# Second PSUM bank for the first tiles' first product, an earlier first LoRA product, column-wise first pass, and GpSimd's power ahead of its gathers

## The diff under test

Odd tiles below 4 put their first product into `qt_ps`, so that TensorE waits for the output before the last one instead of the last one, up to tile 4. The first LoRA product is issued after the transposes of the second of the four chunks of the first matrix; VectorE makes its factor ahead of the last chunk's sum, and ScalarE fills the factors' right side after two chunks. ScalarE turns the first tile's high part (`turned_high(0)`) after rounding the first column of the first matrix, and the first tile's first pass waits for one column at a time. VectorE's work on the second matrix's weights moves: the last two chunks' raster to the place ahead of the first matrix's low parts, the second chunk's rounding into step 0, the fourth chunk's into step 2; ScalarE's last scaling stands behind the low part. GpSimd's step begins with the power; the factors' gather stands between `lifted` and `q`, the base gather behind `q`, and both take up a tile one step earlier.

```diff
@@ -186,7 +186,11 @@
-        FIRST, LAST = -5, TILES + 3 + LAG
+        FIRST, LAST = -6, TILES + 3 + LAG
+        def first_bank(t):
+            return qt_ps if t % 2 == 1 and t < 2 + LAG else y_ps
@@ -231,8 +235,7 @@
             pool.wait_ge(consts_ready, 3)
             pool.wait_ge(ids_ready, 1)
-            def step(i):
-                t = i + 5
+            def gather_factors(t):
                 if exists(t):
                     pr = t // 2
@@ -240,13 +243,16 @@
                     pool.indirect_dma_start(a_rows[pr % 2][:, t % 2, :], None, lora_a,
                                             bass.IndirectOffsetOnAxis(ap=ids[:, t:t + 1], axis=0))\
                         .then_inc(a_landed[pr % 2], 16)
-                t = i + 4
+            def gather_base(t):
                 if exists(t):
                     wait(pool, h0_ready, t - 3)
                     pool.indirect_dma_start(base[t % 4][:], None, embed,
                                             bass.IndirectOffsetOnAxis(ap=ids[:, t:t + 1], axis=0))\
                         .then_inc(base_landed[t % 4], 16)
+            def step(i):
                 if i % 2 == 1 and exists(i + 3):
                     pr = (i + 3) // 2
                     wait(pool, a_landed[pr % 2], 32 * (pr // 2 + 1))
@@ -266,10 +272,14 @@
                 if exists(t):
                     wait(pool, raster_ready, t + 1)
                     pool.tensor_tensor(lifted[:], v[:], raster[:], ALU.subtract).then_inc(lifted_ready, 1)
+                gather_factors(i + 6)
+                t = i - 1
+                if exists(t):
                     wait(pool, lifted_ready, t + 1)
                     wait(pool, qt_turned, t + 1 - DEEP)
                     pool.tensor_tensor(q[t % DEEP][:], lifted[:], raster[:], ALU.add).then_inc(q_ready, 1)
+                gather_base(i + 5)
             for i in range(FIRST, LAST + 1):
                 step(i)
@@ -298,6 +308,12 @@
                                               scale=wf_scale[:, o * KC + b:o * KC + b + 1])
                     last.then_inc(wf_deq_ready, 1)
+            def turned_high(t):
+                wait(act, ht_ready, t + 1)
+                wait(act, y_ready, t - 1)
+                act.activation(hi_t[t % 2][:].rearrange("p c t -> p (c t)"), ht_ps[:], ACT.Copy).then_inc(hi_ready, 1)
             def split_weight(places):
                 for n in places:
                     c = FFN_ORDER[n]
@@ -330,10 +346,8 @@
                     wait(act, var_ready, i)
                     act.activation(junk[:], h0[t % 4][:], ACT.Square, bias=sum0[t % 2][:], scale=-float(D),
                                    accum_out=ssq[i % 2][:, 0:1]).then_inc(ssq0_ready, 1)
-                    wait(act, ht_ready, t + 1)
-                    wait(act, y_ready, t - 1)
-                    act.activation(hi_t[t % 2][:].rearrange("p c t -> p (c t)"), ht_ps[:], ACT.Copy).then_inc(hi_ready, 1)
+                    if t > 0:
+                        turned_high(t)
                 t = i - 1
                 if exists(t):
                     wait(act, cen_ready, t + 1)
@@ -351,8 +365,6 @@
                     scale_weight(range(1))
                 if i == 1:
                     scale_weight(range(1, 3))
-                if i == 2:
-                    scale_weight(range(3, KC))
                 if i == 4:
                     split_weight(range(KC // 2, KC))
                 t = i + 1
@@ -360,6 +372,8 @@
                     wait(act, rest_ready, t + 1)
                     wait(act, y_ready, t - 1)
                     act.activation(lo_t[t % 2][:].rearrange("p c t -> p (c t)"), ht_ps[:], ACT.Copy).then_inc(lo_ready, 1)
+                if i == 2:
+                    scale_weight(range(3, KC))
                 if i == 3:
                     split_weight(range(KC // 2))
                 t = i - 2 - LAG
@@ -370,6 +384,11 @@
                         act.activation(ffn_ps[t % 2][s][:], ffn_ps[t % 2][s][:], ACT.Copy, scale=ratio[t % DEEP][:, s:s + 1])\
                            .then_inc(scaled[s], 1)
+            def round_first(columns):
+                for c in columns:
+                    act.wait_ge(wa_turned, c + 1)
+                    act.activation(wa_hi[:, c, :], turn_ps[c][:], ACT.Copy, scale=-1.0 / D).then_inc(wa_hi_ready, 1)
             def centre_weight(chunks):
                 for o in chunks:
                     act.wait_ge(wa_summed, o + 1)
@@ -378,15 +397,15 @@
             def before(i):
                 if i == -1:
-                    centre_weight(range(KC - 1))
+                    centre_weight(range(2))
                     act.wait_ge(lorab_lo, 1)
                     for u in range(2):
                         act.activation(lora_r[u][64:128, :], lora_bl[64:128, :], ACT.Copy, scale=of_tile[64:128, u:u + 1])\
                            .then_inc(lorab_ready, 1)
-                    centre_weight(range(KC - 1, KC))
-                    for c in range(KC):
-                        act.wait_ge(wa_turned, c + 1)
-                        act.activation(wa_hi[:, c, :], turn_ps[c][:], ACT.Copy, scale=-1.0 / D).then_inc(wa_hi_ready, 1)
+                    centre_weight(range(2, KC))
+                    round_first(range(1))
+                    turned_high(0)
+                    round_first(range(1, KC))
             for i in range(FIRST, LAST + 1):
                 before(i)
@@ -402,7 +421,9 @@
             def attention(t, part):
                 left, right = ((hi_t, wa_hi), (hi_t, wa_lo), (lo_t, wa_hi))[part]
                 for c in range(KC):
-                    last = pe.matmul(y_ps[:], left[t % 2][:, c, :], right[:, c, :],
+                    if t == 0 and part == 0:
+                        pe.wait_ge(wa_hi_ready, c + 1)
+                    last = pe.matmul(first_bank(t)[:], left[t % 2][:, c, :], right[:, c, :],
                                      start=(part == 0 and c == 0), stop=(part == 2 and c == KC - 1))
                 return last
@@ -417,6 +438,15 @@
                 wait(pe, h0_ready, 2 * pr)
                 wait(pe, a_rep_ready, pr + 1)
                 pe.transpose(lora_ps[:, 0:P], a_rep[:].rearrange("p s r -> p (s r)"), ident[:]).then_inc(at_turned, 1)
+            def lora(t):
+                if exists(t):
+                    wait(pe, h0_ready, t)
+                    wait(pe, at_ready, t // 2 + 1)
+                    if t == 0:
+                        pe.wait_ge(lorab_ready, 4)
+                    pe.matmul(lora_ps[:], a_t[:], lora_r[t % 2][:], start=True, stop=True).then_inc(lora_ready, 1)
             def turn_second(chunks):
                 for o in chunks:
@@ -445,11 +475,9 @@
             def step(i):
                 if exists(i):
-                    if i == 0:
-                        pe.wait_ge(wa_hi_ready, KC)
                     wait(pe, hi_ready, i + 1)
-                    wait(pe, h1_ready, i)
+                    wait(pe, h1_ready, i if i > 2 + LAG else i - 1)
                     attention(i, 0)
                 if i % 2 == 0 and 0 <= i <= 2 + LAG:
@@ -474,18 +502,14 @@
                     wait(pe, q_ready, t + 1)
                     wait(pe, qt_ready, t)
+                    if t == 0:
+                        pe.wait_ge(h1_ready, 2 + LAG)
                     for c in range(KC):
                         cs = slice(c * P, (c + 1) * P)
                         last = pe.matmul(qt_ps[:, cs], q[t % DEEP][:, cs], ident_b[:], start=True, stop=True)
                     last.then_inc(qt_turned, 1)
-                t = i + 2
-                if exists(t):
-                    wait(pe, h0_ready, t)
-                    wait(pe, at_ready, t // 2 + 1)
-                    if t == 0:
-                        pe.wait_ge(lorab_ready, 4)
-                    pe.matmul(lora_ps[:], a_t[:], lora_r[t % 2][:], start=True, stop=True).then_inc(lora_ready, 1)
+                if i != -2:
+                    lora(i + 2)
                 if exists(i):
                     wait(pe, lo_ready, i + 1)
                     attention(i, 2).then_inc(y_ready, 1)
@@ -516,6 +540,8 @@
                             last = turn(wa_in, o, c)
                             if o == KC - 1:
                                 last.then_inc(wa_turned, 1)
+                        if o == 1:
+                            lora(0)
             for i in range(FIRST, LAST + 1):
                 before(i)
@@ -570,6 +596,14 @@
                     dve.wait_ge(wf_t_ready, o + 1)
                     dve.tensor_tensor(wf_q[:, o, :], wf_raster[:, o, :], wf_t[:, o, :], ALU.subtract).then_inc(wf_q_ready, 1)
+            def split_factors(pr):
+                if exists(2 * pr):
+                    wait(dve, ahi_ready, pr + 1)
+                    wait(dve, lora_ready, 2 * pr)
+                    dve.scalar_tensor_tensor(out=a_t[:], in0=a_hi[:].bitcast(F32), scalar=minus_low[:, 1:2],
+                                             in1=lora_ps[:, 0:P], op0=ALU.mult, op1=ALU.add).then_inc(at_ready, 1)
```

(21 more changed lines are left out.)

## The computation

```python
def layernorm(x):
    return (x - mean(x)) / sqrt(var(x) + 1e-5)          # over the last axis

def quant_dequant(x):                                   # blocks of 128 elements
    s = max(abs(block)) / 448.0
    return float8_e4m3fn(block / s).astype(float32) * s

h = embed[x] + (lora_A[x] @ lora_B) * 2.0               # 8192 tokens, D = 512, rank 16
h = h + layernorm(h) @ (attn_W + attn_delta_W).T        # the first matrix, 512 x 512
h = h + quant_dequant(layernorm(h)) @ quant_dequant(ffn_W).T   # the second matrix
```

## Baseline

| what | value |
|---|---|
| median of 3 runs (lowest, highest) | 418.76 us (418.5, 424.51) |
| the profiled execution's own time | 417.77 us |
| its span | 415.8 us |
| TensorE busy | 388.7 us (93%) |
| VectorE busy | 374.0 us (90%) |
| GpSimd busy | 347.3 us (84%) |
| ScalarE busy | 332.8 us (80%) |
| TensorE's share of the chain that ended last | 86% |
| first output of tile 0, 4 and 63 (line 655) starts at | 27.78, 51.27 and 397.69 us |

### Its profile

The page is one execution under the profiler, slowest core; times in us unless marked ns, Lnnn a source line. Parts: engine busy times, 40 slices in busy tenths (PEclk is TensorE's granted clock), DMA queues, the critical chain, the costliest instruction groups (busy, mean ns, idle before and its releaser), DMA issues.

```text
span 415.8 us, 7717 instructions
## 1 busy us (share of the span) xinstructions
PE 388.7 (93%) x1984; PEld 303.8 (73%) x1984; DVE 374.0 (90%) x977; ACT 332.8 (80%) x722; POOL 347.3 (84%) x365
## 2 busy tenths in 40 slices
PE   0477999999999999999999999999999999999986
PEld 0356677777787778777777777777877787777853
DVE  4697899999999999999999999999999999999895
ACT  4977888888888888888888888888888888888854
POOL 6467989998998889998999899988999899895670
PEclk9998999999999999999999999999999999999999
DMA  7611123232323232332232223323333323231112
GB/s 235 201 41 40 31 74 96 86 103 79 101 80 103 82 101 79 103 94 88 79 102 88 95 96 85 101 82 102 80 102 83 100 80 103 91 101 45 47 72 107
DMA packets 18435, 38.02 MB, mean 91 GB/s; under 512 B 3416, under 2 KB 4440, under 8 KB 18392
## 3 DMA queue, kind: packets, MB, share of 16 engines
q0 software_dynamic: 7168, 17.31, 17.3%
q1 hardware_dynamic: 11088, 19.96, 12.6%
q10 hardware_dynamic: 136, 0.26, 0.3%
HBM read 20.74 MB, written 16.78 MB: 90 GB/s over the span
## 4 chain that ended last, share of the span: by engine, by line
PE 86%; DVE 6%; ACT 3%; issue 2%; DMA 1%; POOL 1%; SPq 0%; DVEq 0%; POOLq 0%
PE y_ps L405 40%; PE ffn_ps L410 14%; PE ffn_ps L412 14%; PE ht_ps L465 6%; PE lora_ps L488 4%; PE qt_ps L479 3%; PE ht_ps L495 3%; DMA wf_in<-in_L_ffn_weight_dram 1%; ACT wf_v L290 1%; PE lora_ps L419 1%; DVE h L590 1%; DVE h L586 1%; DVE v L621 1%; ACT wa_in L376 1%; DVE bmax L602 1%
## 5 line engine op out<-in xcount | busy, mean ns | idle before, releaser
L410 PE MATMUL ffn_ps<-wf_hi,q_t 128*128 128x512 f32 x256 | 102.2, 399 | 1.9 <-DVE h L590 0.9
L412 PE MATMUL ffn_ps<-wf_lo,q_t 128*128 128x512 f32 x256 | 101.2, 395 | 0.0
L247 POOL DMA_INDIRECT base<-_L_tok_embed_weight_dram,ids x64 | 67.4, 1053 | 19.4 <-issue 19.1
L370 ACT ACTIVATE ffn_ps<-ffn_ps,ratio 128x512 f32<-128x512 f32 x128 | 78.8, 660 | 5.2 <-PE ffn_ps L412 5.2
L272 POOL TENSOR_TENSOR q<-lifted,raster 128x512 bf16<-128x512 f32 x64 | 75.1, 1174 | 5.0
L362 ACT ACTIVATE lo_t<-ht_ps 128x512 fp32r<-128x512 f32 x64 | 38.3, 598 | 51.2 <-PE ht_ps L495 51.2
L268 POOL TENSOR_TENSOR lifted<-v,raster 128x512 f32<-128x512 f32 x64 | 74.5, 1164 | 4.6 <-DVE raster L641 4.5
L240 POOL DMA_INDIRECT a_rows<-in_L_tok_lora_A_dram,ids x64 | 65.8, 1028 | 12.6 <-issue 9.0
L405 PE MATMUL y_ps<-wa_lo,hi_t 128*128 128x512 f32 x256 | 76.1, 419 | 0.0
L405 PE MATMUL y_ps<-wa_hi,hi_t 128*128 128x512 f32 x256 | 71.9, 402 | 3.8 <-DVE h L655 3.7
L405 PE MATMUL y_ps<-wa_hi,lo_t 128*128 128x512 f32 x256 | 69.8, 394 | 0.0
(11 more groups left out here) (72 smaller groups left out, 691.3 us busy)
## 6 DMA issues: line engine op xcount, KB each, us to landing
out<-h SPq DMA_DIRECT2D x64, 256.0 KB, 2.0
wf_in<-in_L_ffn_weight_dram SPq DMA_DIRECT2D x4, 256.0 KB, 5.1
wa_in<-in_L_attn_W_dram SPq DMA_DIRECT2D x4, 256.0 KB, 6.4
wd_in<-in_L_attn_delta_W_dram SPq DMA_DIRECT2D x4, 256.0 KB, 7.3
a_rows<-in_L_tok_lora_A_dram,ids POOLq DMA_INDIRECT x64, 3.0
base<-_L_tok_embed_weight_dram,ids POOLq DMA_INDIRECT x64, 3.8
lora_b<-in_L_tok_lora_B_dram ACTq DMA_DIRECT2D x1, 256.0 KB
ids_raw<-in_x_dram SPq DMA_DIRECT2D x1, 32.0 KB, 1.7
```

What stands on the lines that cost most here:

```text
L247: pool.indirect_dma_start(base[t % 4][:], None, embed, bass.IndirectOffsetOnAxis(ap=ids[:, t:t + 1], axis=0))\
L370: act.activation(ffn_ps[t % 2][s][:], ffn_ps[t % 2][s][:], ACT.Copy, scale=ratio[t % DEEP][:, s:s + 1])\
L410: pe.matmul(ffn_ps[t % 2][s][:], q_t[t % 2][:, b, :], wf_hi[:, b, :], start=not last, stop=False, skip_group_check=True)
L412: return pe.matmul(ffn_ps[t % 2][s][:], q_t[t % 2][:, b, :], wf_lo[:, b, :], start=False, stop=last, skip_group_check=True)
```

## On the chip

Slower: a run takes 0.79% more time than it did.

The changed kernel takes 421.33 us (median of 6 runs, 420.48 to 421.99) where the kernel before took 418.63 us in the same comparison: the ratio is 1.0079, with a 95% interval of 1.0066 to 1.0091. By the medians it is slower by 2.7 us; the ratio leaves out two executions of the kernel before in a slower state (about 424.5 us) that the median counts, and gives 3.3 us.

The account below looks back on a forecast made before the run. TensorE was taken to bound the steady part, so only the fill could gain, with a ceiling of some 7 us; carrying 2.5 us gave 418.76 - 2.5 = 416.3 us, range 413.6 to 418.7, within 2% at 0.95.

Parts of the forecast that it names:

- TensorE sets the end in the steady part: Steady loop: TensorE busy 100.00 of 100.00 us, 5.87 us a tile; the change takes no work off it.
- GpSimd has no rest, and reordering gives nothing in the steady rate: Steady loop: GpSimd busy 90.59 of 100 us, 0.3 us issue gap ahead of each base gather; reordering gains nothing.
- Some 2.5 us are carried into the steady part: Pipeline fill: of a ceiling of some 7 us, 2.5 us were expected to remain as gain in the steady part.
- The first sum, the second product and the second output: Fill: sum about 2 us sooner; product gains from its own bank; second output loses the 2.2 us rounding ahead.
- the first output: Fill: expected again near 28 us, as ScalarE squares later and VectorE rounds two weight chunks (2.6 us) in its step.
- the clock dip: Fill, 30 to 40 us: TensorE's granted clock is 0.83, worth 1.7 us; the third tile perhaps starts without it.
- The later terms: Fill, from the third tile: about 2.3 us sooner, rounding one step later takes 1.4 back, power's 0.87 us wait removed.
- The wait of 0.87 us for the power: Fill, fourth output: putting the power ahead of the gathers was to remove this wait of 0.87 us.
- 2.3 - 1.4 + 0.87: Fill: third tile 2.3 us sooner, moved rounding costs 1.4 us, fourth output's wait for the power of 0.87 us removed.
- The way to the other side that I named: Steady loop: GpSimd, held between power and raster, falls behind TensorE 0.07 us a tile; 64 tiles lose 4.5 us, near 420.8.

## Looking back

### Why the prediction was wrong

**Measured cause.** The changed kernel took 421.33 us, where the kernel before took 418.63 and 416.3 was forecast. In the loop GpSimd's new order does one thing: the factors' gather and the rounding instruction `q` change places, so that `q` stands straight ahead of the base gather. VectorE's `var` (two columns of variances) then falls on `q` and lasts until `q` ends (612 ns instead of 232), and `v` (the scaled rows), next on VectorE, starts only there. The base gather ends only 0.84 us after `v`, so that it takes 1.31 us instead of 1.06. That closes a ring over two engines: `q`, `v`, the rest of the base gather, `rstd`, `lifted`, the factors' gather, `q`. It takes 5.976 us a tile, where the kernel before takes 5.889. The new order alone in the kernel before measured 423.31 us at 5.976 us a tile; the changed kernel with only the factors' gather moved back behind `q` measured 416.71 us at 5.889. That the ring runs through `v` is shown by making only 256 of `v`'s 512 columns: 416.26 us at 5.889 with the new order kept, and no change in the rate of the kernel before.

**"TensorE sets the end in the steady part": borne out before, wrong after.** The kernel before keeps 5.889 us a tile even with VectorE relieved of half of `v`. In the changed kernel TensorE still reads 100.00 of 100.00 us busy, with 9 matmuls fewer in it. The busy share of an engine whose ends are modelled hid its waits; the count of instructions and the wait of its factor transpose (6.4 us in 200 us, 0.2 before) showed them.

**"GpSimd has no rest, and reordering gives nothing in the steady rate": this step failed.** I added GpSimd's busy time and gaps and took the sum as fixed, whatever the order. The sum isn't: what a gather costs depends on which of VectorE's instructions is under way as it starts, and on which of GpSimd's VectorE had to wait for. By the means, the base gather grew by 0.25 us (1.06 to 1.31) and the gaps ahead of it and of `q` shrank by 0.15 and 0.04; that is 0.06 of the 0.087 us by which a tile grew, and the rest lies in small pieces. Over 53 tiles it made 4.6 us.

**"Some 2.5 us are carried into the steady part": too much, 1.6 us at the output of tile 5.** The first sum, the second product and the second output came 2.1, 2.2 and 2.7 us sooner, much as forecast, the first output came at 27.22 us (forecast near 28), and the clock dip is gone. The later terms came out smaller. VectorE's rounding of the last weight chunk, one step later, took 1.36 us back at the third output (1.4 forecast). The wait of 0.87 us for the power did go at the fourth output, but won only 0.40 there: ScalarE scaled that chunk ahead of the next `cen`, for which VectorE waited 0.68 us instead of 0.18, and TensorE waited 2.49 us for the chunk's transposes. The terms that the prediction gives numbers, 2.3 - 1.4 + 0.87, make 1.8 us and not 2.5. Nor did the power's place remove its wait: with the factors' gather put back behind `q`, GpSimd's instructions stand in the kernel before's order, and the fourth output comes at 44.12 us without that wait (44.08 in the changed kernel). So mended, the kernel took 416.71 us, 1.4 us less than the kernel before beside it.

**The way to the other side that I named** (GpSimd idle between its power and the raster, since the gathers no longer fill that wait) had nearly the right size, 0.07 us a tile and 420.8 us against 0.088 and 421.33, but by luck, not by the cause. In the loop no gather stood between them in the kernel before either. In the changed kernel GpSimd isn't idle there at all, and the time is lost inside instructions, in `var` and in the base gather. I gave this side too little weight: the range ended at 418.7 us, although GpSimd was known to have no rest at the rate of the kernel before, and so nothing in hand for an order that costs it more.

**The next wrong idea, from the profile after:** VectorE at 97% busy looks like the new bound. Two more reciprocals a tile ahead of `var`, which put it off by 0.11 us, left the rate at 5.978 us and shortened `var` from 612 to 496 ns, so that busy time was waiting. VectorE's work behind `v` does count: 0.26 us more in `power` made a tile 0.15 us longer (431.43 us).

**What stays open.** That the base gather ends some 0.83 us after `v` wherever `v` was under way as it began is read from the traces and borne out by halving `v`; why it does is not shown, and a form of `v` with one SBUF input wasn't tried. The half `v` alone also relieves VectorE, and only together with the run that loaded VectorE ahead of `var` does it speak for the ring. That the 5.889 us of the kernel before is TensorE's own need was not measured by itself. With half of `v` in the changed kernel, though, VectorE waited 7.6 us for TensorE and GpSimd 6.0 us for the raster in 200 us, at the same 5.889, so that neither of these two sets it there.

### What to carry to other kernels

Where GpSimd runs without a pause beside a VectorE near 95%, an order of instructions that is "only" permuted can change what they cost: look which of the two engines' instructions start on top of each other, and compare the mean of every small instruction before and after. A 2-column instruction that goes from 232 to 612 ns is waiting, and its busy time isn't work. Write out an engine's sequence across the step's boundary before and after: what read as two gathers moved behind the power was one gather exchanged with `q`. Judge a change of the fill and a change of the loop apart, by the outputs' times tile by tile: here -1.6 us and +4.6 us were bundled in one change, and moving one gather behind `q` keeps the first without the second (416.71 us).

### What the runs showed of the hardware

- VectorE's small tensor_scalar, issued during GpSimd's tensor_tensor on SBUF (1.17 us), ended 0.03 to 0.04 us after it in all 44 tiles from 80 to 340 us: it took 612 ns on average, where it took 169 to 342 in the kernel before.
- The indirect base gather took 0.96 to 0.97 us on GpSimd with half of `v`, which began inside it. It ended 0.81 to 0.85 us after the whole `v`, which has two SBUF inputs, where that had begun before it and ended more than 0.1 us into it; so it came to 1.30 to 1.31 us in the changed kernel from 100 to 300 us.
- Such a ring locks its phase: in the changed kernel `v` ended 0.46 or 0.47 us after the base gather's start in all 43 tiles from 80 to 340 us, where in the kernel before the offset drifts from -0.2 to 0.6 us.
- Gaps on GpSimd ahead of a gather were 0.31 us behind another gather and 0.16 us behind a tensor_tensor.
